# Adaptive-norm transformer block on eight cores: fused products a group earlier, an output product ahead of three weighings, the last one by head, expert weights scaled in unit 5

## The chip, the cores and the metric

The kernel runs on one Trainium2 chip, on 8 cores at once. Each core computes one of the 8 batch rows; the weights are the same on all. The metric is the device time in microseconds (us) of the slowest core.

## What is computed

Per core there is one batch row: x of 1024 tokens by 128 channels. The reference, cut to its core:

```python
h = _layernorm(x) * (1 + ca) + sa
# attention: 8 heads of 64, softmax over 1024 keys
qk = (h @ W_qk + b_qk).reshape(b, s, H, D_HEAD, 2);  q, k = qk[..., 0], qk[..., 1]
v = (h @ W_v + b_v).reshape(b, s, H, D_HEAD)
attn = softmax(einsum("bihd,bjhd->bhij", q, k) * scale)
o = einsum("bhij,bjhd->bihd", attn, v).reshape(b, s, V_DIM)
x = x + ga * (_layernorm(o @ W_out + b_out, ln_gamma, ln_beta) + h) * RSQRT2
h = _layernorm(x) * (1 + cb) + sb
# feed-forward: a linear product plus 2 of 8 low-rank experts (rank 4)
weights, idx = top_k(softmax(h @ gate_w.T), 2)
t = einsum("nd,nkdr->nkr", h, left[idx])
lora = sum(weights * einsum("nkr,nkro->nko", t, right[idx]))
x = x + gb * (h @ W_lin.T + b_lin + lora)
```

sa, ca, ga, sb, cb, gb are six vectors of 128 computed from a small conditioning vector.

## The kernel before

**Units and steps.** Attention runs in 8 units (0 to 7). A unit is one pair of heads for one half of the queries (512); the two halves are called half zero (q = 0) and half one (q = 1) in the code. Half zero is finished first. Each unit has 8 steps, one per tile of 128 keys, 64 steps in all, taken two at a time in 32 groups; a group is written (n, part), with unit n and part 0 to 3. LAST is 7. Every engine has its own list of instructions, written out by hand, and waits on semaphores; nothing is scheduled by a tool.

**A group on TensorE (PE).** `rows` gives scores for the row maxima of a later unit (L1176), then `columns` twice gives the transposed scores of two steps (L1204, with the maxima subtracted at L1213), then `rows` again, then small products put in by hand, then `weigh` for the two steps before (L1223, probabilities times v). Each product of `rows` and `columns` has 64 rows; the two heads of a pair lie in rows 0 to 63 and 64 to 127. In unit 7 there are no `rows` left.

**A group on the others.** VectorE (DVE) takes the row maxima (L835, one for each `rows`, and `rows` waits until the maxima before it are done), ScalarE (ACT) exponentiates each step (L577), GpSimd (POOL) adds up each unit's probabilities for the softmax denominators (`sum_step`, L479) and normalizes the output of units 0 to 5 (L445). The last two additions of unit 7 are on DVE (`late_sum`, L879).

**Output products.** `project(n)` (L1246) multiplies the normalized output oT of unit n by W_out into one bank of PSUM, `ps_misc`; `add_y(n)` (L872, DVE) adds that bank to y_acc. There is one oT and one `ps_misc`, so `normalize(6)` (L862, on DVE) waits for `project(5)`, and `project(6)` waits for `normalize(6)` and for `add_y(5)`. When `add_y(6)` is done, PE transposes y_acc (`y_turn(1, k)`, L1284), then weighs the last step, 63.

**Unit 7's own output product** is `late_project` (L1264): 8 products of 64 rows by 128 columns, for four token tiles and two heads, from the output that is not yet normalized, into a bank for each head. Each fp32 product is two records in the profile. `late_denominators(head)` (L1255, 4 products, 8 records) gives the denominators of one head, `late_inverse` (L1086) inverts them and `late_y(k, head)` (L887) scales and adds on DVE. On PE the order is: denominators of head 0, `late_project`, denominators of head 1. From the second head's `late_y` on, the rest of half one (layernorm, second layernorm, router, experts) is a chain on DVE.

**Fused products.** `fused(0, i)` (L1297) multiplies the second layernorm's input of half zero by linear, router and expert-left weights together. DVE reads the result in `read_router` (L943), takes the logits (L958, L960) and `read_linear` (L950).

**Expert weights.** `gated_weights(2)` (L808) multiplies the 128x512 right-hand expert weights by the gate, once, on DVE.

Of the kernel before, what the change touches and what calls it, by code (L numbers as in the profile page):

```python
# [57 lines left out]
def build_adaln(nc, x, w_qk, b_qk, w_v, b_v, w_out, vectors, w_fused, right, c_col, wmod, out):  # L58
# [31 lines left out]
    with ExitStack() as ctx:  # L90
# [575 lines left out]
        def _(dve):  # L666
# [214 lines left out]
            def late_y(k, head):  # L881

                y, i = ff[1].yn[:, k, :], head * IT + k
                if head == 0 and k == 0:
                    wait(dve, out_mm, NU)
                    wait(dve, y_rest_made, 1)
                own.did(V.scalar_tensor_tensor(out=y, in0=y_late[head][:, k * P:(k + 1) * P], scalar=late_rden[:, i:i + 1],  # L887
                                               in1=y, op0=ALU.mult, op1=ALU.add))
# [143 lines left out]
            for g in range(GROUPS):  # L1032
# [20 lines left out]
                if n == 4 and part in (0, 2, 3):  # L1053
                    gated_weights((0, 2, 3).index(part))
# [8 lines left out]
                if (n, part) == (LAST, 0):  # L1063
                    x2_norm(0)
                    for k in range(IT):
                        reciprocal(LAST - 1, k)
                    normalize(LAST - 1)
                if (n, part) == (LAST, 2):
                    add_y(LAST - 2)
                    for k in range(IT):  # L1070
                        read_router(0, k)
                    logits(0)
                    for k in range(IT):
                        read_linear(0, k)
            for t in range(POOL_LAST + 1, JT - 1):
                late_sum(t, slice(0, 2 * BANK))
# [39 lines left out]
        def _(pe):  # L1116
# [141 lines left out]
            def late_project():  # L1258

                wait(pe, o_copied, NU)  # L1260
                for k in range(IT):
                    for head in range(2):
                        at = head_rows(head)
                        mm = T.matmul(y_late[head][:, k * P:(k + 1) * P], o_sb[at, k * P:(k + 1) * P], wo_sb[at, UNITS[LAST][0], :], start=True, stop=True)  # L1264
# [139 lines left out]
            for g in range(GROUPS):  # L1404
# [35 lines left out]
                if part == 3 and n == LAST:  # L1440
                    pe.wait_ge(rden_made, 1)
                    for i in range(2):
                        fused(0, i)
                if part == 3 and n == 6:
# [48 lines left out]
                if (n, part) == (LAST, 3):  # L1493
                    pe.wait_ge(y_added, LAST - 1)
                    project(LAST - 1)
# [6 lines left out]
            late_project()  # L1502
            late_denominators(1)
            weighted_turn(0)
# [64 lines left out]
```

## Time and profile before

| | us |
|---|---|
| median of 3 runs | 222.55 (222.47 to 222.78) |
| the profiled execution | 222.37 |
| its span, first to last instruction, slowest core (core 6) | 220.6 |
| spans of the 8 cores | 219.4 to 220.6 |
| PE busy | 211.6 (96%) |
| POOL busy | 161.2 (73%) |
| DVE busy | 155.3 (70%) |
| ACT busy | 102.7 (47%) |

The chain that ended last is 84% PE and 10% DVE. PE is hardly ever idle in attention, so a microsecond is saved there only where PE waits, or where its list gets shorter. After some 204 us the chain is DVE's. The granted clock of PE was 1.00 in every stretch from 185 us to 218 us. All times of one instruction below are microseconds from the start of core 6's span.

### The profile page before, as it was taken

What the parts mean: (1) busy time and instruction counts of PE and PEld (TensorE: products, weight loads), DVE (VectorE), ACT (ScalarE), POOL (GpSimd) and SP (SyncE); (2) the same over time, 40 slices, a digit from 0 to 9 for tenths busy, and PEclk for the clock granted to TensorE, in tenths of its full rate; (3) what the DMA queues carried; (4) which work ended last, traced back from release to release, by engine and by line L of the source; (5) the groups of instructions that cost most, each with busy time, mean ns of one, the idle gap of its engine ahead of it and who ended that gap; (6) DMA issues with size and microseconds to landing.
All of it is one profiled execution on the core that took longest, in us unless ns stands there. A gap on an engine that the chain in (4) does not pass through costs nothing.

```text
span 220.6 us, 3476 instructions; the slowest of 8 cores (219.4 to 220.6 us)
## 1 busy us (share of the span) xinstructions
PE 211.6 (96%) x1230; PEld 113.6 (52%) x1230; DVE 155.3 (70%) x353; ACT 102.7 (47%) x147; POOL 161.2 (73%) x90
## 2 busy tenths in 40 slices
PE   7999998999999999999999999899999999999992
PEld 3575565555555554555445545454554435446642
DVE  0887877586586678557845978586767399178995
ACT  2575676544653645445435434453464336334210
POOL 4144726589689979887989799979989999992020
PEclk9999999999999999999999999999999999999997
DMA  5640000000001001000100010001000000000101
GB/s 132 161 93 4 0 0 0 3 1 1 0 18 33 0 1 39 13 0 0 39 13 0 5 46 2 0 12 41 0 3 25 25 0 3 0 0 1 51 0 48
DMA packets 6801, 4.48 MB, mean 20 GB/s; under 512 B 2760, under 2 KB 6272, under 8 KB 6784
## 3 DMA queue, kind: packets, MB, share of 16 engines
q1 hardware_dynamic: 6064, 4.12, 7.1%
q10 hardware_dynamic: 720, 0.14, 0.3%
q8 instruction: 10, 0.16, 0.3%
q14 instruction: 7, 0.06, 0.1%
HBM read 2.13 MB, written 0.52 MB: 12 GB/s over the span
## 4 chain that ended last, share of the span: by engine, by line
PE 84%; DVE 10%; issue 2%; ACT 2%; POOL 1%; DVEq 0%; POOLq 0%; ACTq 0%
PE psum L1223 25%; PE psum L1204 20%; PE psum L1176 10%; PE psum L1213 6%; PE psum L1324 3%; PE psum L1246 3%; PE psum L1131 3%; PE psum L1138 2%; PE psum L1235 2%; PE psum L1132 1%; PE psum L1329 1%; DVE mx L835 1%; DVE rightb L808 1%; DVE w_stage L887 1%; PE psum L1148 1%
## 5 line engine op out<-in xcount | busy, mean ns | idle before, releaser
L479 POOL TENSOR_TENSOR prob_sum<-prob_sum,probs 128x1024 f32<-128x1024 f32 x46 | 110.0, 2391 | 18.9 <-ACT probs L577 15.1
L835 DVE TENSOR_REDUCE mx<-psum 128x2 f32<-128x1024 f32 x64 | 78.0, 1224 | 34.9 <-PE psum L1176 34.8
L577 ACT ACTIVATE probs<-psum 128x1024 f32<-128x1024 f32 x64 | 63.1, 1024 | 61.6 <-PE psum L1213 61.5
L1223 PE MATMUL psum<-probs,v 128*64 128x512 f32 x256 | 62.2, 605 | 0.0
L1223 PEld LDWEIGHTS psum<-probs,v 128*64 128x64 f32 x256 | 15.4, 136 | 30.6 <-issue 24.4
L1176 PE MATMUL psum<-k_hi,q_hi 64*128 64x512 f32 x128 | 29.0, 450 | 0.9 <-DVE mx L835 0.6
L1204 PE MATMUL psum<-q_hi,k_hi 64*128 64x512 f32 x128 | 25.9, 400 | 0.0
L1204 PE MATMUL psum<-q_lo,k_hi 64*128 64x512 f32 x128 | 25.4, 391 | 0.0
L1213 PE MATMUL psum<-m_rows,minus 64*128 64x512 f32 x128 | 25.3, 388 | 0.0
L1204 PE MATMUL psum<-q_hi,k_lo 64*128 64x512 f32 x128 | 25.3, 388 | 0.0
L1176 PEld LDWEIGHTS psum<-k_hi,q_hi 64*128 64x128 f32 x128 | 12.0, 183 | 17.8 <-issue 13.6
L479 POOL TENSOR_TENSOR prob_sum<-probs 128x1024 f32<-128x1024 f32 x8 | 19.1, 2393 | 1.6 <-ACT probs L577 1.6
L1204 PEld LDWEIGHTS psum<-q_hi,k_hi 64*128 64x128 f32 x128 | 12.1, 185 | 4.4 <-issue 2.5
L1213 PEld LDWEIGHTS psum<-m_rows,minus 64*128 64x128 f32 x128 | 12.2, 184 | 2.7
L1204 PEld LDWEIGHTS psum<-q_hi,k_lo 64*128 64x128 f32 x128 | 12.2, 184 | 2.6
L1204 PEld LDWEIGHTS psum<-q_lo,k_hi 64*128 64x128 f32 x128 | 12.2, 184 | 2.4
L852 DVE RECIPROCAL den_inv<-den_sb 128x128 f32<-128x128 f32 x12 | 11.3, 943 | 0.0
L1324 PE MATMUL psum<-ident 128*128 128x512 f32 x16 | 9.8, 767 | 1.5 <-POOL ident L405 1.5
L468 POOL TENSOR_TENSOR w_stage<-w_stage,bc 128x512 f32<-128x512 f32 x1 | 1.3, 1264 | 13.0 <-DVE norm_rs L720 13.0
L419 POOL TENSOR_TENSOR w_lo<-w_stage,w_hi 128x256 fp32r<-128x256 f32 (+2 forms) x3 | 3.8, 1280 | 7.6 <-ACT w_hi L510 7.6
L550 ACT COPY o_sb<-psum 128x512 f32<-128x512 f32 x8 | 4.7, 587 | 9.2 <-PE psum L1223 7.3
L1131 PE MATMUL psum<-h_hi,w_hi 128*128 128x512 f32 x16 | 7.8, 485 | 1.0 <-ACT v L540 0.7
(230 smaller groups left out, 251.7 us busy)
## 6 DMA issues: line engine op xcount, KB each, us to landing
rden<-den_inv SPq DMA_DIRECT2D x48, 32.0 KB, 1.9
x_sb<-in_x SPq DMA_DIRECT2D x2, 256.0 KB, 4.8
wmod_sb<-in_wmod SPq DMA_DIRECT2D x1, 256.0 KB, 2.8
w_stage<-in_w_v SPq DMA_DIRECT2D x1, 256.0 KB, 3.1
wo_sb<-in_w_out SPq DMA_DIRECT2D x1, 256.0 KB, 3.7
out<-x2b SPq DMA_DIRECT2D x2, 128.0 KB, 1.8
out<-w_stage SPq DMA_DIRECT2D x2, 128.0 KB, 1.9
m_rows<-mT SPq DMA_DIRECT2D x14, 2.0 KB
```

The source lines that it names most:

```text
L479: G.tensor_tensor(total, so_far, probs[(n * JT + t) % RING][:], ALU.add).then_inc(summed, 1)
L550: A.copy(o_sb[:], ps_o).then_inc(o_copied, 1)
L577: A.activation(probs[j % RING][:], scores(j).rearrange("p k n -> p (k n)"), ACT.Exp, scale=SCALE).then_inc(exp_done, 1)
L835: V.tensor_reduce(mx2[:, i % 2, :, i // 2], rows_banks(r), AX, ALU.max).then_inc(rows_max, 1)
L852: V.reciprocal(den_inv[:, at], den_sb[:, at]).then_inc(inv_made, 1)
L1131: T.matmul(bank, weights(w_hi, p, k), h_hi[:, toks], start=True, stop=False)
L1176: mm = T.matmul(rows_banks(r)[:, head, :], q_hi[at, pair, q0:q0 + P], k_hi[at, pair, keys], start=True, stop=True)
L1204: T.matmul(banks[:, head, :], k_part[at, pair, keys], q_part[at, pair, toks], start=(i == 0), stop=False)
L1213: mm = T.matmul(banks[:, head, :], minus[at, :], m_rows[n % 2][at, :], start=False, stop=True)
L1223: mm = T.matmul(ps_o[head * DH:(head + 1) * DH, :], v[:, t, h * DH:(h + 1) * DH], probs[j % RING][:, head * BANK:(head + 1) * BANK], start ...
L1246: T.matmul(ps_misc, wo_sb[:, UNITS[n][0], :], oT[:], start=True, stop=True).then_inc(out_mm, 1)
L1324: T.matmul(bank, ident[:], over_tiles(ident[:]), start=True, stop=True)
```

## The change

Four edits, in the lists of DVE and PE:

1. `gated_weights(2)` goes from group (4, 3) to group (5, 0) on DVE.
2. `fused(0, 0)` and `fused(0, 1)` go from group (7, 3) to group (7, 2) on PE. On DVE in group (7, 2) the reads of the fused products now come first, then `normalize(6)` and `add_y(5)`, which stood ahead of them.
3. `project(6)` on PE goes from behind the weighings of steps 60 and 61 to ahead of them, so that three weighings (60, 61, 62) follow it.
4. `late_project` is split by head, and the second head's part goes behind the second head's denominators; `late_y` waits for each head's part.

```diff
             def late_y(k, head):
-                if head == 0 and k == 0:
-                    wait(dve, out_mm, NU)
+                if k == 0:
+                    wait(dve, out_mm, NU + head)
                     wait(dve, y_rest_made, 1)
...
-                if n == 4 and part in (0, 2, 3):
-                    gated_weights((0, 2, 3).index(part))
+                if n == 4 and part in (0, 2):
+                    gated_weights(part // 2)
+                if (n, part) == (5, 0):
+                    gated_weights(2)
...
                     for k in range(IT):
                         reciprocal(LAST - 1, k)
-                    normalize(LAST - 1)
                 if (n, part) == (LAST, 2):
-                    add_y(LAST - 2)
                     for k in range(IT):
                         read_router(0, k)
                     logits(0)
                     for k in range(IT):
                         read_linear(0, k)
+                    normalize(LAST - 1)
+                    add_y(LAST - 2)
...
-            def late_project():
+            def late_project(head):
 
                 wait(pe, o_copied, NU)
                 for k in range(IT):
-                    for head in range(2):
-                        at = head_rows(head)
-                        mm = T.matmul(y_late[head][:, k * P:(k + 1) * P], o_sb[at, k * P:(k + 1) * P], wo_sb[at, UNITS[LAST][0], :], start=True, stop=True)
+                    at = head_rows(head)
+                    mm = T.matmul(y_late[head][:, k * P:(k + 1) * P], o_sb[at, k * P:(k + 1) * P], wo_sb[at, UNITS[LAST][0], :], start=True, stop=True)
                 mm.then_inc(out_mm, 1)
...
-                if part == 3 and n == LAST:
+                if part == 2 and n == LAST:
                     pe.wait_ge(rden_made, 1)
                     for i in range(2):
                         fused(0, i)
+                if part == 3 and n == LAST:
+                    pe.wait_ge(y_added, LAST - 1)
+                    project(LAST - 1)
...
-                if (n, part) == (LAST, 3):
-                    pe.wait_ge(y_added, LAST - 1)
-                    project(LAST - 1)
             weigh(STEPS - 2)
...
             weigh(STEPS - 1)
             late_denominators(0)
-            late_project()
+            late_project(0)
             late_denominators(1)
+            late_project(1)
             weighted_turn(0)
```

DVE at the turn from unit 4 to unit 5 (L835 are the row maxima, L852 the reciprocals of unit 4's denominators), as one piece of the difference:

```order
 L804 COPY wfb<-wf 128x40
-L835 TENSOR_REDUCE mx<-psum 128x2 x2
+L835 TENSOR_REDUCE mx<-psum 128x2 x4
 L808 TENSOR_TENSOR rightb<-right_bd,bc 128x512
-L835 TENSOR_REDUCE mx<-psum 128x2 x3
+L835 TENSOR_REDUCE mx<-psum 128x2
 L852 RECIPROCAL den_inv<-den_sb 128x128
```

The scaling of the expert weights moves behind two more row maxima.

DVE in unit 7:

```order
 L856 RECIPROCAL rden<-den_sb 128x128 x4
-L862 TENSOR_TENSOR oT<-o_sb,rden 128x512
-L872 TENSOR_TENSOR y_acc<-psum,y_acc 128x512
 L943 SCALAR_TENSOR_TENSOR lt<-psum,norm_rs,shift_bias 128x40 x4
 L958 MAX top<-lt 128x8 x4
 L960 TENSOR_TENSOR lg<-lt,top 128x32
 L950 SCALAR_TENSOR_TENSOR x2b<-psum,norm_rs,x2b 128x128 x4
+L862 TENSOR_TENSOR oT<-o_sb,rden 128x512
+L872 TENSOR_TENSOR y_acc<-psum,y_acc 128x512
 L879 TENSOR_TENSOR prob_sum<-prob_sum,probs 128x1024
```

The normalization of unit 6 and the addition of unit 5's product now stand between the reads of the fused products and the last sums.

PE from the columns of step 63 on, before (L1246 is `project(6)`, L1297 `fused`, L1264 `late_project`):

```order
L1213 MATMUL psum<-m_rows,minus 128x512 x2
L1297 MATMUL psum<-wfb,h2T 128x168 x4
L1223 MATMUL psum<-probs,v 64x512 x4
L1246 MATMUL psum<-oT,wo_sb 128x512
L1223 MATMUL psum<-probs,v 64x512 x2
L1284 MATMUL psum<-ident,y_acc 128x128 x4
L1223 MATMUL psum<-probs,v 64x512 x2
L1255 MATMUL psum<-ones,prob_sum 128x64 x4
L1264 MATMUL psum<-wo_sb,o_sb 128x128 x8
L1255 MATMUL psum<-ones,prob_sum 128x64 x4
L1302 MATMUL psum<-ident,tw 128x128
```

The same place in the changed kernel, whose lines are one or two higher:

```order
L1215 MATMUL psum<-m_rows,minus 128x512 x2
L1248 MATMUL psum<-oT,wo_sb 128x512
L1225 MATMUL psum<-probs,v 64x512 x6
L1285 MATMUL psum<-ident,y_acc 128x128 x4
L1225 MATMUL psum<-probs,v 64x512 x2
L1257 MATMUL psum<-ones,prob_sum 128x64 x4
L1265 MATMUL psum<-wo_sb,o_sb 128x128 x4
L1257 MATMUL psum<-ones,prob_sum 128x64 x4
L1265 MATMUL psum<-wo_sb,o_sb 128x128 x4
L1303 MATMUL psum<-ident,tw 128x128
```

The fused products are gone from here (they now stand between the columns of step 61 and the weighing of step 58), the output product is ahead of six weighing products instead of two, and the eight products of the last output product are four and four.

## Rows read from the trace of the kernel before

**Rows 1.** Chain that ended last, 202 to 205 us: start, us, engine and line
```profile
203.27 1.13 DVE w_stage L887 x4
...
204.52 0.61 DVE w_stage L887 x2
```

**Rows 2.** PE's timeline, groups (4, 0) and (5, 0): start, us, line, operands, records
```profile
115.79 0.51 PE L1176 MATMUL psum<-k_hi,q_hi 64*128 64x512 f32 x2
...
118.30 1.08 PE L1223 MATMUL psum<-probs,v 128*64 128x512 f32 x4
...
136.00 0.51 PE L1176 MATMUL psum<-k_hi,q_hi 64*128 64x512 f32 x2
...
138.93 0.49 PE L1176 MATMUL psum<-k_hi,q_hi 64*128 64x512 f32 x2 [0.58 <-DVE mx L835]
139.35 1.08 PE L1223 MATMUL psum<-probs,v 128*64 128x512 f32 x4
```

**Rows 3.** DVE's timeline around the scaling of the expert weights
```profile
119.56 0.53 DVE L802 TENSOR_TENSOR wfb<-wf,bc 128x128 f32<-128x128 f32 x1
...
135.39 2.26 DVE L808 TENSOR_TENSOR rightb<-right_bd,bc 128x512 f32<-128x512 f32 x1
...
142.33 1.23 DVE L835 TENSOR_REDUCE mx<-psum 128x2 f32<-128x1024 f32 x1 [1.64 <-PE psum L1176]
```

**Rows 4.** POOL's timeline around it, each instruction by itself
```profile
134.73 2.37 POOL L479 TENSOR_TENSOR prob_sum<-prob_sum,probs 128x1024 f32<-128x1024 f32 x1
...
137.25 2.64 POOL L479 TENSOR_TENSOR prob_sum<-prob_sum,probs 128x1024 f32<-128x1024 f32 x1
...
139.84 1.27 POOL L445 TENSOR_TENSOR oT<-o_sb,rden 128x512 f32<-128x512 f32 x1
```

**Rows 5.** PE's timeline, end of unit 7, [idle before <- releaser]
```profile
190.74 1.12 PE L1246 MATMUL psum<-oT,wo_sb 128*128 128x512 f32 x2
...
193.83 1.41 PE L1297 MATMUL psum<-wfb,h2T 128*128 128x168 f32 x8
195.17 1.94 PE L1223 MATMUL psum<-probs,v 128*64 128x512 f32 x8
197.04 1.13 PE L1246 MATMUL psum<-oT,wo_sb 128*128 128x512 f32 x2
198.09 1.08 PE L1223 MATMUL psum<-probs,v 128*64 128x512 f32 x4
199.37 0.66 PE L1284 MATMUL psum<-ident,y_acc 128*128 128x128 f32 x4 [0.20 <-DVE y_acc L872]
```

**Rows 6.** DVE's timeline, same stretch
```profile
192.00 0.82 DVE L862 TENSOR_TENSOR oT<-o_sb,rden 128x512 f32<-128x512 f32 x1 [4.74 <-PE psum L1246]
192.74 0.68 DVE L872 TENSOR_TENSOR y_acc<-psum,y_acc 128x512 f32<-128x512 f32 x1
194.71 1.00 DVE L943 SCALAR_TENSOR_TENSOR lt<-psum,norm_rs,shift_bias 128x40 f32<-128x40 f32 x4 [1.29 <-PE psum L1297]
```

**Rows 7.** POOL's timeline, same stretch, each instruction by itself
```profile
189.92 2.35 POOL L479 TENSOR_TENSOR prob_sum<-prob_sum,probs 128x1024 f32<-128x1024 f32 x1
...
192.41 2.64 POOL L479 TENSOR_TENSOR prob_sum<-prob_sum,probs 128x1024 f32<-128x1024 f32 x1
```

**Rows 8.** PE's timeline, last output product and later
```profile
200.97 1.10 PE L1255 MATMUL psum<-ones,prob_sum 128*128 128x64 f32 x8
202.00 1.16 PE L1264 MATMUL psum<-wo_sb,o_sb 64*128 64x128 f32 x16
203.09 1.10 PE L1255 MATMUL psum<-ones,prob_sum 128*128 128x64 f32 x8
...
211.98 2.74 PE L1324 MATMUL psum<-ident 128*128 128x512 f32 x6
...
216.66 1.13 PE L1319 MATMUL psum<-rightb,twT 128*128 128x128 f32 x8 [0.45 <-ACT twT L568]
```

**Rows 9.** DVE's timeline, the first reads of half one's fused products
```profile
212.77 0.76 DVE L943 SCALAR_TENSOR_TENSOR lt<-psum,norm_rs,shift_bias 128x40 f32<-128x40 f32 x4
```

## Prediction, written before the changed kernel ran

> **What bounds the kernel.** I read the page's chain first: 84% of it is PE, and its last 16 us are DVE's. In attention, then, only a wait of PE or a shorter list for it can save time, and in the tail only what lets DVE start the second head's `late_y` (L887, at 204.52 us [rows 1]) earlier, since from there DVE runs nearly without a gap to the end. I then read who waited for whom on PE: two waits after the start-up lie on attention's path, one in group (5, 0) [rows 2] and one ahead of the transposes of y_acc [rows 5]. Last I laid POOL's timeline beside DVE's for every DVE instruction that the change moves, because some of them take far longer than their size. All times are on the clock of the kernel before, core 6, so a shift is a difference on that clock.
>
> **How DVE and POOL meet.** The scaling of the expert weights (L808, 512 elements) takes 2.26 us from 135.39 [rows 3], the normalization L862, also 512 elements, 0.82 us from 192.00 [rows 6]. Both read two operands from SBUF. The POOL sum that runs beside the first started at 134.73, took 2.37 and ended at 137.10; L808 ended at 137.65, 0.55 later. The POOL sum beside the second ran from 189.92 to 192.27; L862 ended at 192.82, again 0.55 later [rows 4, 7]. So the instruction waits until POOL's current one ends and then needs 0.55 us. POOL's next one, in turn, is stretched: 2.64 instead of 2.37 us in both places. L872 reads one operand from PSUM and takes 0.68 us beside a running POOL sum [rows 6]; it does not wait.
>
> The Trainium skill, SBUF — State Buffer, section "Who interferes with whom", says that a DVE instruction with two SBUF inputs and a GpSimd instruction that reads SBUF exclude each other for whole instructions, whoever came first. The trace agrees, with the two 0.55 above. If DVE were merely slowed beside POOL, as L808's 2.26 us alone could be read, a normalization in POOL's way would take 2.26 us wherever it starts; by that reading the moved one below ends at 195.62 instead of 195.33, and the sum is 0.3 us larger.
>
> **1. Expert weights, a gain of 0.84 us.** From the group's first `rows` to its first `weigh` an undisturbed group takes 118.30 - 115.79 = 2.51 us, group (5, 0) takes 139.35 - 136.00 = 3.35 [rows 2]. PE's second `rows` waits there for a row maximum that stands behind L808 on DVE; it costs 0.84 us, in full on the path. After the change L808 stands behind both maxima of group (5, 0). In the undisturbed group the instruction at that place (L802) starts 119.56 - 115.79 = 3.77 us after the first `rows` [rows 2, 3], so L808 is ready at 139.77. POOL's sum from 137.25 is no longer stretched and ends near 139.6, its normalization (1.27 us [rows 4]) runs to 140.85, and L808 ends at 140.85 + 0.55 = 141.40. The next maximum could start at 142.33 [rows 3] less 0.84, that is 141.49. So nobody waits for L808: its cover is the idle time of DVE ahead of that maximum, 1.64 us. If the cover were not enough, with the whole 2.26 us from 139.77, the maximum would start 0.54 late, and since about 0.4 of that is slack ahead of PE's second `rows`, 0.2 us would be given back. Bounds for this part: a gain of 0.84, or of 0.6; I take 0.84, since the POOL rows carry it.
>
> **2. Fused products a group earlier: no PE time, but two DVE instructions move with them.** PE does the same 193.83 to 195.17, 1.34 us [rows 5], before `project(5)` instead of behind the last columns. Its input is copied a group earlier still, and the reciprocals stand ahead of that, so it doesn't wait. But `project(5)` starts 1.34 later, at 192.08. L862 started 192.00 - 190.74 = 1.26 us after the start of `project(5)` [rows 5, 6], so `normalize(6)` can now start at 193.34. DVE is also free only then: it reads the fused products from 0.88 us after their start (194.71 - 193.83), that is from 189.8, and its logits subtraction, with two SBUF inputs, may have to sit out POOL's sum until 192.3, with 1.1 us of `read_linear` behind it.
>
> Here is the price. POOL's last sum now starts at 192.41 and, no longer stretched, ends at 192.41 + 2.37 = 194.78 [rows 7]. A normalization that is ready at 193.34 sits in the middle of it, where the one of before was ready 0.27 us ahead of a boundary. It ends at 194.78 + 0.55 = 195.33, 2.5 us later than before (192.82). `add_y(5)` starts 0.08 earlier than that (as 192.74 against 192.82) and takes 0.68: done at 195.93.
>
> **3. `project(6)` ahead of the weighings.** PE comes to it at 195.17, and it needs both L862 and `add_y(5)`: it starts at 195.98, after a new wait of 0.81 us. Behind it in PE's list are the weighings of steps 60, 61 and 62 and all that follows; they wait too, although their inputs are there. The product takes 197.04 to 198.09, 1.05 us, and the three weighings 1.87 + 0.94 (half of the 1.87 of two) = 2.81 [rows 5]. The transposes start at 195.98 + 1.05 + 2.81 = 199.84. Before they started at 199.37, of which 199.37 - 198.09 - 0.94 = 0.34 was the wait for `add_y(6)`. That wait goes (`add_y(6)` is done near 198.2: product done near 197.1, one late sum held up by a POOL instruction of 1.27 us until 196.5, twice 0.55 for its own 1024 elements, 0.68), but 0.81 comes: **+0.47** in all. Without the new wait it would be -0.34; these are the bounds of this part, and I take the upper end because ready time and boundary are 1.4 us apart.
>
> **4. The last output product by head.** Before, its 16 records (8 products, two heads alternating) take 1.09 us to the next block, 202.00 to 203.09, hardly longer than the 8 records of four products of 128 rows (200.97 to 202.00; L1319's take 1.13 with their end) [rows 8]: the two heads lie in different rows of the array and run in pairs. By head there is no partner. Each half is then 8 records one behind the other, as L1319's with their 128 columns, and takes the 1.09 us that the whole block took. So the first head's half ends no sooner after its start than before. `late_y` of head 1 now waits for the second half and not for `late_inverse`. `late_y` of head 0 started 203.27 - 202.00 = 1.27 us after the block's start [rows 1, 8]; the same behind the second half gives, from 202.00: first half 1.09, denominators of head 1 1.03 (as 200.97 to 202.00), second half until it is read 1.27, that is 205.39 against 204.52: **+0.87**. If a half cost half a block (0.44 saved in each) this part would be about 0. I take 0.87: if records of one head could follow each other twice as fast, L1319's, which are of the same number and length, would take half of 1.13.
>
> **What is late next.** PE's list behind this place is about 0.3 us later than DVE's. The first reader is `fused(1)`: its last record was followed by the next block at 211.98, and DVE came to it at 212.77 [rows 8, 9]. With 0.3 us for that record to end and be seen, 0.5 us of cover remain for 0.3: no cost. It costs what is over 0.5 if PE slips further.
>
> **Sum.** -0.84 + 0.47 + 0.87 = **+0.50 us**. The profiled execution took 222.37, which makes 222.87; against the median 222.55, 0.18 above it, it makes **223.05**.
>
> **Rivals.**
> - *The normalization is not held up* (another phase of POOL, or `normalize(6)` slips in ahead of the last sum). It decides at 192.41, the boundary, against ready at 193.34. Then -0.84 - 0.34 + 0.87 = -0.31: 222.25. For it: nothing in rows; against it: three instructions that ended 0.55 after a boundary or were held to one. Chance 0.10.
> - *The heads don't need each other*: each half takes half a block. Then -0.84 + 0.47 + 0 = -0.37: 222.2. Against it: 8 records of 128 columns take 1.13 us whatever their rows. Chance 0.06.
> - *Faster, both of these*: -0.84 - 0.34 = -1.18, 221.35, what the edits would give if only the named waits changed. Its place is the stretch from 193 to 196 us, and it decides there: PE starts `project(6)` without a gap. Chance 0.07.
> - *Slower: L808's wait stays.* L808 waits for two POOL instructions and the maximum behind it holds up PE in group (5, 1) as it did in (5, 0). The gain of 0.84 shrinks to 0.2 or less: 223.6 to 223.9. Against it: 1.64 us idle at that place. Chance 0.08.
>
> **Numbers.** The forecast case has 0.66; within it I allow 0.25 us either way, for the edges of waits that I took from one core. Low end 222.15 takes in the first two rivals, high end 223.6 part of the last. About 0.2% (0.45 us) is what a measurement of this kernel can tell from no change, and the forecast lies just outside. Of its 0.66 some 0.46 are over that line; with the last rival, slower has 0.54. Within 0.2%: the rest of the forecast case and most of the first two rivals, 0.34. Faster: 0.12.
>
> **What would show it.** In the changed profile: no wait of PE in group (5, 0), and L808 some 1.6 us long; L862 near 2 us long, ending 0.5 us after a POOL sum, and a gap of 0.8 us on PE ahead of the output product that follows the last columns; PE's transposes without a wait; L1265 in two groups of 8 records, each 1.0 to 1.1 us; `late_y` of head 1 waiting on PE and starting 1.35 - 0.84 = 0.5 us later than before. It is wrong if L862 is short, if L1265's halves are half as long, or if group (5, 1) shows a wait of PE.

## The result, and the profile after

| | before | changed |
|---|---|---|
| median of 7 runs each, us | 222.78 (222.16 to 223.38) | 224.53 (223.08 to 225.06) |
| ratio (95% interval) | | 1.0068 (1.0037 to 1.0099) |
| profiled execution, us | 222.37 | 224.79 |
| its span, slowest core, us | 220.6 | 223.0 |

The changed kernel is slower by about 1.5 us (0.8 to 2.2). The forecast was 223.05 with a range of 222.15 to 223.6, so its sign was right and its size was not. A few runs, in which a whole die (four cores) was slower at a lower clock, stand in no median or ratio below. The first view is the list of cores, in the profile of the changed kernel:

```profile
core 1: 220.0 us, clock 1.000
...
core 4: 223.0 us, clock 0.992
core 5: 220.5 us, clock 1.000
core 6: 220.4 us, clock 1.000
core 7: 223.0 us, clock 0.992
```

Core 1 is undisturbed and 3.0 us shorter than the two that set the time. So two questions stand apart: what the edits did on every core, and what happened on cores 4 and 7.

**On every core.** PE's timeline on core 1: group (5, 0), then the end of unit 7 (the columns are as in [rows 5]; L1178 is `rows`, L1225 `weigh`, L1298 `fused`, L1248 an output product, L1285 the transposes, L1257 the denominators, L1265 `late_project`):

```profile
135.01 0.51 PE L1178 MATMUL psum<-k_hi,q_hi 64*128 64x512 f32 x2
...
137.16 0.42 PE L1178 MATMUL psum<-k_hi,q_hi 64*128 64x512 f32 x2
137.51 1.94 PE L1225 MATMUL psum<-probs,v 128*64 128x512 f32 x8
...
187.06 1.41 PE L1298 MATMUL psum<-wfb,h2T 128*128 128x168 f32 x8
188.39 1.94 PE L1225 MATMUL psum<-probs,v 128*64 128x512 f32 x8
190.26 1.13 PE L1248 MATMUL psum<-oT,wo_sb 128*128 128x512 f32 x2
191.31 0.50 PE L1206 MATMUL psum<-q_hi,k_hi 64*128 64x512 f32 x2
...
194.20 1.12 PE L1248 MATMUL psum<-oT,wo_sb 128*128 128x512 f32 x2 [0.77 <-DVE y_acc L872]
195.26 2.79 PE L1225 MATMUL psum<-probs,v 128*64 128x512 f32 x12
197.98 0.66 PE L1285 MATMUL psum<-ident,y_acc 128*128 128x128 f32 x4
...
199.58 1.10 PE L1257 MATMUL psum<-ones,prob_sum 128*128 128x64 f32 x8
200.61 1.16 PE L1265 MATMUL psum<-wo_sb,o_sb 64*128 64x128 f32 x8
201.70 1.10 PE L1257 MATMUL psum<-ones,prob_sum 128*128 128x64 f32 x8
202.73 1.16 PE L1265 MATMUL psum<-wo_sb,o_sb 64*128 64x128 f32 x8
...
204.59 0.67 PE L1314 MATMUL psum<-yn,ident 128*128 128x256 f32 x2 [0.45 <-ACT twT L568]
```

The wait in group (5, 0) of [rows 2] is gone. A wait of 0.77 us stands ahead of the output product that now precedes six weighing products, the transposes of [rows 5] no longer wait, and each half of L1265 has 8 records and takes 1.16 us, as long as the 16 records of [rows 8]. DVE's timeline on the same core answers to [rows 3, 6] and [rows 1]:

```profile
138.77 1.65 DVE L808 TENSOR_TENSOR rightb<-right_bd,bc 128x512 f32<-128x512 f32 x1
...
189.37 1.15 DVE L960 TENSOR_TENSOR lg<-lt,top 128x32 f32<-128x32 f32 x1
190.44 1.11 DVE L950 SCALAR_TENSOR_TENSOR x2b<-psum,norm_rs,x2b 128x128 f32<-128x128 f32 x4
191.52 2.02 DVE L862 TENSOR_TENSOR oT<-o_sb,rden 128x512 f32<-128x512 f32 x1
193.47 0.68 DVE L872 TENSOR_TENSOR y_acc<-psum,y_acc 128x512 f32<-128x512 f32 x1
...
203.98 0.61 DVE L887 SCALAR_TENSOR_TENSOR w_stage<-psum,late_rden,w_stage 128x128 f32<-128x128 f32 x2 [0.91 <-DVE late_rden L1088]
```

And POOL's timeline, same core, against [rows 4, 7]:

```profile
138.59 1.28 POOL L445 TENSOR_TENSOR oT<-o_sb,rden 128x512 f32<-128x512 f32 x1
...
190.61 2.38 POOL L479 TENSOR_TENSOR prob_sum<-prob_sum,probs 128x1024 f32<-128x1024 f32 x1
```

POOL's last sum ended at 192.99 and L862 at 193.54, again 0.55 later. L862 was ready at 191.52, in the middle of the sum. L808 ended 0.55 after POOL's normalization (139.87 and 140.42). The wait that the profile gives for L887 is named after the reciprocal that L887 also needs; that was done at 203.07, 0.91 us before L887 began, so it was PE's second half of L1265 that came last. The chain of waits on this core says so: PE L1265 to 203.08, then L887 at 203.98.

I cut the path into stretches between single records; "columns of step n" is the first record of that step's subtraction of the maxima (L1213, L1215 in the changed kernel). Each length is the same on all 8 cores within 0.05 us, except where the table says otherwise (us):

| from, to | before | changed |
|---|---|---|
| columns of step 36 to columns of step 46 (holds group (5, 0)) | 26.69 | 25.83 |
| to columns of step 62 | 38.88 | 40.23 |
| to the transposes of y_acc | 6.78 | 5.87 |
| to the second head's `late_y` | 5.15 | 6.00 |
| to the first read of half one's fused products | 8.25 | 8.25, on core 4 9.21 |
| to the first of the experts' last four sums | 4.44 | 4.44, on core 4 4.56 |

-0.86, then +1.35 - 0.91 = +0.44 (the fused products and what follows them), then +0.85: together +0.43 us. The prediction had -0.84 + 0.47 + 0.87 = +0.50.

**On cores 4 and 7.** Core 4 lost time at two places. Its x landed late, DVE's first instruction on it against core 1's at 3.58:

```profile
6.27 0.87 DVE L673 BATCH_NORM_STATS2 norm_x_st<-x_sb 128x6 f32<-128x128 f32 x4 [5.34 <-DMA x_sb<-in_x]
```

By the first `columns` it was 1.83 us behind core 1 (31.58 against 29.75), ahead of anything that was changed. The other place is behind the second half of L1265. Core 4 in stretches of 1 us: busy shares of PE, weight loads, DVE, ACT and POOL, then the granted clock:

```profile
205.00:206.00 1.00, 1.00 (x9) 0.77 (x7) 0.10 (x2) 0.00 (x0) 0.00 (x0) 1.00 0.00 0
206.00:207.00 1.00, 0.55 (x2) 0.50 (x2) 1.00 (x5) 0.27 (x1) 0.00 (x0) 0.77 0.00 0
207.00:208.00 1.00, 1.00 (x4) 0.73 (x3) 0.97 (x6) 0.00 (x0) 0.00 (x0) 0.50 0.06 16
...
209.00:210.00 1.00, 1.00 (x3) 0.80 (x3) 0.97 (x8) 0.00 (x0) 0.00 (x0) 0.53 0.00 0
210.00:211.00 1.00, 1.00 (x5) 0.59 (x4) 0.93 (x5) 0.72 (x3) 0.00 (x0) 1.00 0.00 0
```

For over 3 us TensorE ran at its lower level, 1.2 instead of 2.4 GHz, and core 4's timeline shows the price on the chain of the last stage (core 1's row for the same two records is above, 0.67):

```profile
206.53 1.19 PE L1314 MATMUL psum<-yn,ident 128*128 128x256 f32 x2 [0.45 <-ACT twT L568]
```

By the table that is 0.96 + 0.12 = 1.08 us. On core 1 the clock stayed at 1.00 there, and in the profile of before it was 1.00 from 204 to 213 us on all 8 cores. Core 7 had its low clock at another place, long before any edit:

```profile
11.00:12.00 1.00, 0.68 (x3) 0.55 (x3) 0.97 (x3) 0.90 (x5) 0.12 (x1) 0.59 0.53 102
12.00:13.00 1.00, 1.00 (x4) 0.81 (x3) 1.00 (x3) 0.73 (x2) 0.17 (x1) 0.50 0.95 229
```

The time is that of the slowest of 8 cores, so a loss that falls on one of them now and then counts in full when it does. A profile is one execution; for the other runs there is the mean clock of each core. Below, a run *has a low-clock core* when one of its cores has a mean of 0.992 or less. This doesn't tell the tail from the start. Of the 7 runs of the changed kernel 4 have one, 224.53 to 225.06; the other three took 223.08, 223.83 and 223.90.

### The profile page after: what moved, and what is told of

Read it like the earlier page. It is cut to its first block, busy times and chain, and to the rows that moved or that the text cites. A ratio compares the mean times of both kernels' runs of the same rounds, so it can differ in the third digit from the quotient of the medians.

```text
span 223.0 us, 3477 instructions; the slowest of 8 cores (220.0 to 223.0 us)
## 1 busy us (share of the span) xinstructions
PE 212.8 (95%) x1230; PEld 115.0 (52%) x1230; DVE 158.4 (71%) x353; ACT 102.4 (46%) x147; POOL 161.9 (73%) x90
## 4 chain that ended last, share of the span: by engine, by line
PE 71%; POOL 13%; DVE 8%; issue 3%; DMA 2%; ACT 2%; DVEq 0%; POOLq 0%; ACTq 0%
PE psum L1225 22%; PE psum L1206 16%; POOL prob_sum L479 11%; PE psum L1178 9%; PE psum L1215 5%; PE psum L1133 3%; DMA x_sb<-in_x 2%; PE psum L1248 2%; PE psum L1140 2%; PE psum L1134 2%; PE psum L1237 2%; PE psum L1330 1%; PE psum L1150 1%; PE psum L1257 1%; ACT h_hi L517 1%
## 5 line engine op out<-in xcount | busy, mean ns | idle before, releaser
L835 DVE TENSOR_REDUCE mx<-psum 128x2 f32<-128x1024 f32 x64 | 78.0, 1224 | 34.3 <-PE psum L1178 34.0
L1225 PE MATMUL psum<-probs,v 128*64 128x512 f32 x256 | 62.0, 605 | 0.0
L1225 PEld LDWEIGHTS psum<-probs,v 128*64 128x64 f32 x256 | 15.5, 136 | 30.9 <-issue 24.5
L1178 PE MATMUL psum<-k_hi,q_hi 64*128 64x512 f32 x128 | 28.8, 449 | 0.3
L1215 PE MATMUL psum<-m_rows,minus 64*128 64x512 f32 x128 | 25.2, 388 | 0.0
L479 POOL TENSOR_TENSOR prob_sum<-probs 128x1024 f32<-128x1024 f32 x8 | 19.6, 2454 | 1.6 <-ACT probs L577 1.6
L1178 PEld LDWEIGHTS psum<-k_hi,q_hi 64*128 64x128 f32 x128 | 11.9, 183 | 17.0 <-issue 12.6
L1215 PEld LDWEIGHTS psum<-m_rows,minus 64*128 64x128 f32 x128 | 12.1, 184 | 2.8
L852 DVE RECIPROCAL den_inv<-den_sb 128x128 f32<-128x128 f32 x12 | 11.3, 943 | 0.0
L1325 PE MATMUL psum<-ident 128*128 128x512 f32 x16 | 8.7, 694 | 1.5 <-POOL ident L405 1.5
L1133 PE MATMUL psum<-h_hi,w_hi 128*128 128x512 f32 x16 | 8.3, 517 | 1.0 <-ACT v L540 0.7
```

The lines of the kernel that those rows point to most:

```text
L479: G.tensor_tensor(total, so_far, probs[(n * JT + t) % RING][:], ALU.add).then_inc(summed, 1)
L835: V.tensor_reduce(mx2[:, i % 2, :, i // 2], rows_banks(r), AX, ALU.max).then_inc(rows_max, 1)
L852: V.reciprocal(den_inv[:, at], den_sb[:, at]).then_inc(inv_made, 1)
L1133: T.matmul(bank, weights(w_hi, p, k), h_hi[:, toks], start=True, stop=False)
L1178: mm = T.matmul(rows_banks(r)[:, head, :], q_hi[at, pair, q0:q0 + P], k_hi[at, pair, keys], start=True, stop=True)
L1215: mm = T.matmul(banks[:, head, :], minus[at, :], m_rows[n % 2][at, :], start=False, stop=True)
```

## The experiments

### The edits one by one

**again** is the changed kernel once more. **paired** is the changed kernel with the fourth edit undone: one `late_project` for both heads, ahead of the second head's denominators. **only_heads** is the kernel before with the fourth edit alone, **only_weights** with the first alone.

> The changed kernel once more, timed in five rounds, since its first median lay 1.75 us above the kernel before while its stages on undisturbed cores add up to +0.43 us only. Theory A (the stages are all): the per-stage shifts are the same on every core (group (4,3) to (5,2) -0.86, end of columns to transposes of y_acc -0.91 beside +1.35 for the fused products that moved into the stage ahead, transposes to the second head's late_y +0.85), and the median is 0.4 to 0.5 us above the kernel before; the rest of the first result was cores that started late. Theory B (the tail's clock): one core or more of a run shows the granted clock of PE fallen to its lower level behind the last output product, which cost that core about 1 us in the first profile; then the median is again 1 to 2 us above.

> The changed kernel with the last output product as before, both heads in one block. If the halves by head cost what the trace of the changed kernel shows, the second head's late_y starts 0.85 us earlier than in the changed kernel on every core, and the kernel is 0.4 us faster than the kernel before (-0.86 + 0.44 = -0.42). Theory A: 0.4 faster than before. Theory B: the half-filled products also bring the clock down in the tail, so here the clock stays up, and the gap to the changed kernel is more than 0.85 us, up to 2.

> The kernel before with the last output product split by head, and nothing else of the change. Theory A: +0.85 us against the kernel before, all of it between the transposes of y_acc and the second head's late_y. Theory B: +0.85 and in some runs another 1 us for a slowest core whose clock fell in the tail: +1 to +2. If records of one head could follow each other faster, it would be 0 or a gain.

> The kernel before with the scaling of the expert weights in group (5,0), and nothing else of the change. Both theories: -0.85 us, no wait of PE left in group (5,0), and the scaling takes 1.65 us instead of 2.26 because it then waits for a shorter POOL instruction. If the wait only moved to group (5,1): within 0.2 us of the kernel before.

The kernel before took 222.93 here (29 runs). The last column counts runs with a low-clock core.

| kernel | median, us (runs) | ratio (95%) | stretches, us, against before | low-clock runs |
|---|---|---|---|---|
| again | 223.31 (12) | 1.0019 (0.9997 to 1.0041) | +0.43 | 3 of 12 |
| paired | 222.68 (12) | 0.9989 (0.9966 to 1.0012) | -0.42 | 2 of 12 |
| only_heads | 225.06 (7) | 1.0087 (1.0057 to 1.0118) | +0.85 | 5 of 7 |
| only_weights | 222.09 (12) | 0.9954 (0.9931 to 0.9976) | -0.86 | 0 of 12 |

In the stretches each edit has the size that the sum gave it, and they add up: `paired` has 5.15 us ahead of `late_y` and `only_heads` 6.00. The times agree with the stretches, with one exception: `only_heads` is 2.1 us slower where its stretches say 0.85. (The intervals of `again` and `paired` include no change, so their times alone would not show it.) And the changed kernel, run 12 times more, is slower by 0.38 us, inside the prediction's range. In the profile of **again** core 3 fell to the lower clock at the same place as core 4 above (9.21 us for the last stretch but one). The kernels with an excess over their stretches have the last output product by head, and in the changed kernel the excess comes and goes.

### The late normalization

Is the wait ahead of `project(6)` the work of the second edit, of the third, or of both? **only_fused** is the kernel before with the second edit alone:

```diff
-                    normalize(LAST - 1)
                 if (n, part) == (LAST, 2):
-                    add_y(LAST - 2)
                     for k in range(IT):
                         read_router(0, k)
...
                         read_linear(0, k)
+                    normalize(LAST - 1)
+                    add_y(LAST - 2)
...
-                if part == 3 and n == LAST:
+                if part == 2 and n == LAST:
                     pe.wait_ge(rden_made, 1)
```

> The kernel before with the fused products a group earlier and the order of DVE that goes with it, and nothing else: the output product stays behind the weighings of steps 60 and 61, the weights and the last product as before. The normalization of unit 6 then waits for POOL's sum as in the changed kernel (about 2 us long, ending 2.5 us later than before), but PE comes to the output product 1.87 us later than in the changed kernel, so nobody waits for it. The reads are off DVE by then, so add_y(6) is done as soon as its product is, and the transposes' wait of 0.34 us goes: -0.3 us against the kernel before (columns to transposes 5.1 us). Then it was the third edit, the product ahead of the weighings, that turned the late normalization into a wait of PE. If the moved reads alone cost PE something, the time is that of the kernel before or above.

Measured: 222.61 (11 runs) against 222.88 (16), ratio 0.9987 (0.9977 to 0.9996); no low-clock runs. The stretches are 40.22, 5.18 and 5.19, together -0.22 us. DVE's timeline on core 1 of `only_fused` has the same late normalization:

```profile
193.17 2.00 DVE L862 TENSOR_TENSOR oT<-o_sb,rden 128x512 f32<-128x512 f32 x1
195.10 0.68 DVE L872 TENSOR_TENSOR y_acc<-psum,y_acc 128x512 f32<-128x512 f32 x1
```

and PE's has no wait, since `project(6)` comes only at 196.88, behind two weighings:

```profile
195.02 1.94 PE L1223 MATMUL psum<-probs,v 128*64 128x512 f32 x8
196.88 1.12 PE L1246 MATMUL psum<-oT,wo_sb 128*128 128x512 f32 x2
```

**weights_product** is the kernel before with the first edit and with `project(6)` ahead of the three weighings; fused products and DVE's order stay.

> The kernel before with the scaling in group (5,0) and the output product ahead of three weighings, but the fused products where they were and the last product in pairs. The reads of the fused products, two late sums and add_y(6) are then as late on DVE as before, so the transposes wait about 0.3 us for add_y(6) as before, only nearer to it: 0 for the moved product, -0.86 in all. If the moved product alone were worth something, up to -0.34 more. No wait at the output product: its normalization ended 2.4 us earlier.

Measured: 222.03 (9 runs), ratio 0.9956 (0.9937 to 0.9975), as good as `only_weights`. The product's move alone is worth nothing (6.79 against 6.78), because PE then waits for `add_y(6)` ahead of the transposes. PE's timeline, core 1:

```profile
197.66 0.65 PE L1286 MATMUL psum<-ident,y_acc 128*128 128x128 f32 x4 [0.55 <-DVE y_acc L872]
```

So neither edit alone has the new wait; both together have it. Two kernels take the cause of it away. **sum_halved** is the changed kernel with POOL's last sum of unit 7 in two instructions of 512 columns, so that DVE finds a boundary in the middle:

```diff
+                if (n, t) == (LAST, POOL_LAST):
+                    for at in (slice(0, BANK), slice(BANK, 2 * BANK)):
+                        add = G.tensor_tensor(total[:, at], so_far[:, at], probs[(n * JT + t) % RING][:, at], ALU.add)
+                    add.then_inc(summed, 1)
+                    return
```

> The changed kernel with POOL's last sum of unit 7 in two instructions of 512 columns instead of one of 1024. Theory P (the normalization of unit 6 waits until POOL's current instruction ends, then needs 0.55 us): it now waits only for the first half, ends some 1.1 us earlier, add_y(5) is done before PE comes to the output product, PE's wait of 0.77 us there goes, and the stretch from the columns of step 62 to the transposes of y_acc is 5.1 us instead of 5.87. About 0.8 us less than the changed kernel, 0.35 less than the kernel before. Rival theory S (DVE is merely slowed beside POOL, or the wait comes from the later project(5) alone): the instruction's length changes nothing, 5.87 stays, the time is that of the changed kernel.

Measured: PE's wait is gone and the stretch to the transposes is 5.03 us. L862 (here L867) takes 0.91 us where it took 2.02:

```profile
191.89 0.91 DVE L867 TENSOR_TENSOR oT<-o_sb,rden 128x512 f32<-128x512 f32 x1
```

By its stretches this kernel is 0.41 us faster than the kernel before. Its time is 223.47 (12 runs) against 222.93 (29), ratio 1.0022 (1.0006 to 1.0039), 0.5 us slower. Here the excess is at its largest, and the next part takes it up.

**product_first_paired** is `paired` with `project(5)` on PE ahead of the fused products, and `normalize(6)` and `add_y(5)` on DVE ahead of their reads:

```diff
                 if part == 2 and n == LAST:
+                    pe.wait_ge(h2_made, 2)
+                    project(LAST - 2)
                     pe.wait_ge(rden_made, 1)
                     for i in range(2):
                         fused(0, i)
...
```

> The version that both readings point to: the changed kernel with project(5) ahead of the fused products (and the normalization of unit 6 and add_y(5) ahead of the reads on DVE again), and the last output product with both heads in pairs. Theory P: the normalization is ready at the same place in POOL's sums as in the kernel before, 2.4 us ahead of need, so PE has no wait at the output product (5.1 us from columns to transposes); together with the scaling of the expert weights -0.86 - 0.34 = -1.2 us against the kernel before. If the reads, which now stand behind the normalization, make add_y(6) late, the transposes wait and the gain is -0.9 or less.

Measured: **221.27** (7 runs) against 222.93, ratio 0.9915 (0.9889 to 0.9940), the best of all kernels here. PE's timeline on core 1:

```profile
187.65 1.13 PE L1248 MATMUL psum<-oT,wo_sb 128*128 128x512 f32 x2
188.61 1.30 PE L1299 MATMUL psum<-wfb,h2T 128*128 128x168 f32 x8
189.84 1.94 PE L1225 MATMUL psum<-probs,v 128*64 128x512 f32 x8
...
193.75 1.12 PE L1248 MATMUL psum<-oT,wo_sb 128*128 128x512 f32 x2
194.81 2.79 PE L1225 MATMUL psum<-probs,v 128*64 128x512 f32 x12
197.53 0.66 PE L1286 MATMUL psum<-ident,y_acc 128*128 128x128 f32 x4
```

Neither the product nor the transposes wait. The reason that the expectation gave did not hold, though: the normalization did not find the place in POOL's sums that it had in the kernel before (0.82 us). DVE's timeline, core 1:

```profile
188.91 2.69 DVE L862 TENSOR_TENSOR oT<-o_sb,rden 128x512 f32<-128x512 f32 x1 [2.90 <-PE psum L1248]
```

It takes 2.69 us, 2.69 to 2.73 on the other cores, longer than in the changed kernel. It costs nothing because it ends at 191.60, and `project(6)` comes only at 193.75. The stretches are -1.45 us where -1.2 was expected. A part of the rest stands in the rows: the product takes 0.96 us to the next block instead of 1.05 (190.26 to 191.31 above), the fused products 1.23 instead of 1.33. The first pair of numbers in a row of PE, as `128*64`, says how many rows and columns of the array a product uses; I call it the form. The product now has a block of its own form, `128*128`, behind it, and the fused products have one ahead, where both had other forms (`64*128`, `128*64`) on both sides. The Trainium skill, TensorEngine Tiling (Array Packing), section "Key Properties", says that a change of the tiling mode drains TensorE; the trace agrees, with 0.1 us for a change.

### What one head's product costs

**heads_full** is `only_heads`, but each product runs over all 128 rows, with the other head's rows of W_out set to zero (the result is the same; the two copies of W_out, which ScalarE makes in group (2, 2), are not shown):

```diff
-                    mm = T.matmul(y_late[head][:, k * P:(k + 1) * P], o_sb[at, k * P:(k + 1) * P], wo_sb[at, UNITS[LAST][0], :], start=True, stop=True)
+                    mm = T.matmul(y_late[head][:, k * P:(k + 1) * P], o_sb[:, k * P:(k + 1) * P], wo_one[head][:], start=True, stop=True)
```

> The kernel before with the last output product by head, as in only_heads, but each product over all 128 rows, with the other head's rows of W_out zero (two copies made on ScalarE in group (2,2), where it is idle). The same number of records at the same spacing. Time of undisturbed cores: as only_heads, +0.85 us. Theory B1 (half-filled products bring the clock down in the tail): cores with a mean granted clock of 0.992 are as rare as in the kernel before, and the median is +0.9. Theory B2 (it is the order, a longer wait of DVE and a later block of other products, that does it): they are as frequent as in only_heads, 5 runs of 7, median +1.5 to 2.

Measured: 223.31 (12 runs) against 222.93, ratio 1.0010 (0.9991 to 1.0030); 5.53 us to `late_y`, +0.38 and not +0.85; no low-clock runs in 12. PE's timeline, core 1 (L1271 is the product):

```profile
199.75 1.10 PE L1263 MATMUL psum<-ones,prob_sum 128*128 128x64 f32 x8
200.69 1.11 PE L1271 MATMUL psum<-wo_one,o_sb 128*128 128x128 f32 x8
201.63 1.00 PE L1263 MATMUL psum<-ones,prob_sum 128*128 128x64 f32 x8
202.47 1.11 PE L1271 MATMUL psum<-wo_one,o_sb 128*128 128x128 f32 x8
```

A half takes 0.94 us to the next block instead of 1.09, the denominators between the halves 0.84 instead of 1.03. So of the 0.85 us about half is that 8 records of one head are not shorter than 16 of two. The other half (0.47) went with the 64-row form; the changes between forms, which the split adds, are about enough for it at the 0.1 us for each that was seen above.

### The clock

What makes the clock fall behind L1265? One theory: half the array's rows stand idle in those blocks, although PE is busy (9.86 of the 10 us from 196 to 206 on core 4 of the changed kernel, with 0.45 us idle just before the fall, as in the kernels where the clock stays up). The rival: it is only when they run, or chance. **heads_filled** is `only_heads` with a partner for each product, from the other head's rows into a bank that nobody reads (work is added, none is left out); **only_heads_again** is its partner in the same comparison.

```diff
                 for k in range(IT):
-                    at = head_rows(head)
+                    other, at = head_rows(1 - head), head_rows(head)
+                    T.matmul((warm_bank, psum[:, 2, :])[head][:, k * P:(k + 1) * P], o_sb[other, k * P:(k + 1) * P], wo_sb[other, UNITS[LAST][0], :], start=True, stop=True)
                     mm = T.matmul(y_late[head][:, k * P:(k + 1) * P], o_sb[at, k * P:(k + 1) * P], wo_sb[at, UNITS[LAST][0], :], start=True, stop=True)
```

> As only_heads, but beside each product of one head's rows stands a product of the other head's rows into a bank that nobody reads, so that both halves of the array's rows work; the blocks take the same time as in only_heads. Undisturbed cores: +0.85 us, as only_heads. If half-filled rows bring the clock down in the tail (B1), no more cores at a mean clock of 0.992 than in the kernel before and a median of +0.9; if it is the later end of these blocks (B2), as many as in only_heads and +1.5 to 2.

> only_heads once more, beside heads_filled on the same chip, to compare how often a core's clock falls: B1 and B2 both say in about half of the runs or more, median +1 to +2.

**halved_filled** is `sum_halved` with the same partners. **halved_full_late** is `sum_halved` with the 128-row products of `heads_full`, one unused product more ahead of each half, so that they are no sooner done. **halved_paired** is `sum_halved` with the last output product in one block again.

> sum_halved, whose every timed run had cores at a mean granted clock of 0.992 and whose profile shows the clock fall behind the last output product on two cores (1.08 us each), with a partner of the other head's rows beside each product of that block, written to banks nobody reads. The same times of all blocks. B1 (rows half in use in those blocks bring the clock down): no more such cores than in the kernel before, slowest core about 1 us less than sum_halved's, near 222.6. B2 (not the rows, but that these blocks make the stretch end later): cores at 0.992 in every run again, 223.5.

> sum_halved with the last product by head over all 128 rows (the other head's rows of W_out zero), and one more product of 128 rows and columns ahead of each half, into a bank nobody reads, so that the second half ends as late as in sum_halved within 0.1 us. B1: no more cores at 0.992 than in the kernel before. B2: they are in every run.

> sum_halved with the last product in one block, both heads in pairs. The second head's late_y 0.85 us earlier; -1.2 us against the kernel before on undisturbed cores (-0.86 - 0.34). Both B1 and B2: no more cores at 0.992 than in the kernel before, so in the slowest core about 1.9 us less than sum_halved: 221.6. If the clock still falls in every run, neither the half-filled rows nor the later end is its cause, but what stands ahead of them.

| kernel | rows in use in L1265's blocks | median, us (runs) | ratio (95%) | to `late_y`, us | low-clock runs |
|---|---|---|---|---|---|
| only_heads | 64 | 225.06 (7) | 1.0087 (1.0057 to 1.0118) | 6.00 | 5 of 7 |
| only_heads_again | 64 | 224.47 (6) | 1.0065 (1.0043 to 1.0086) | 6.00 | 3 of 6 |
| heads_filled | 128 | 224.11 (6) | 1.0065 (1.0039 to 1.0090) | 6.02 | 2 of 6 |
| sum_halved | 64 | 223.47 (12) | 1.0022 (1.0006 to 1.0039) | 6.00 | 12 of 12 |
| halved_filled | 128 | 222.91 (10) | 0.9972 (0.9938 to 1.0006) | 6.02 | 1 of 10 |
| halved_full_late | 128 | 222.57 (10) | 0.9976 (0.9942 to 1.0009) | 5.97 | 1 of 10 |
| halved_paired | 128 | 222.01 (8) | 0.9947 (0.9909 to 0.9985) | 5.2 | 3 of 8 |

The kernel before had a low-clock core in 12 of 98 runs. The last three rows stand against 223.24 (24 runs), the four above them in the order of the table against 222.93, 222.88, 222.88 and 222.93. `halved_paired` is 1.2 us faster than the kernel before, what its stretches say. Its three low-clock runs had 0.987 to 0.989 on such a core. One of them is its profile, where the low clock of that core stands at 11 to 15 us; the loss there is ahead of the tail.

In the profile of `sum_halved` two cores fell, 1 and 6, both with 9.22 us instead of 8.25. Core 1 in stretches of 1 us:

```profile
204.00:205.00 1.00, 0.68 (x5) 0.36 (x3) 0.49 (x2) 0.27 (x1) 0.00 (x0) 1.00 0.00 0
205.00:206.00 1.00, 0.88 (x3) 0.80 (x4) 1.00 (x6) 0.00 (x0) 0.00 (x0) 0.77 0.06 16
206.00:207.00 1.00, 1.00 (x4) 0.72 (x4) 0.93 (x9) 0.00 (x0) 0.00 (x0) 0.50 0.00 0
```

The same stretches of core 1 of `halved_filled`, whose blocks end at nearly the same time:

```profile
204.00:205.00 1.00, 0.55 (x6) 0.29 (x3) 0.72 (x3) 0.27 (x1) 0.00 (x0) 1.00 0.00 0
205.00:206.00 1.00, 1.00 (x5) 0.90 (x6) 1.00 (x6) 0.00 (x0) 0.00 (x0) 1.00 0.00 0
206.00:207.00 1.00, 1.00 (x5) 0.77 (x5) 0.93 (x8) 0.06 (x1) 0.00 (x0) 1.00 0.00 0
```

12 of 12 against 1 of 10 and 1 of 10, with the blocks equally long: for `sum_halved` the empty half of the array is a cause, and the place of these blocks in time alone is not. In its 12 runs 33 of the 96 cores have a mean of 0.992 or less, in the kernel before 12 of 784. One reserve: `sum_halved` ran in another comparison, on another chip, than the two kernels that it is held against. Measured against the kernel before on its own chip it is 0.54 us slower, `halved_filled` 0.33 faster, with stretches of -0.41 and -0.39; and the kernel before had low-clock runs on both chips, 4 of 29 and 5 of 24, so the chips themselves don't look that different. What also stays open is why the clock fell in every run of `sum_halved` and in at most 7 of 19 of the changed kernel, whose blocks are the same and 0.8 us later. For `only_heads` it isn't settled. 8 of 13 runs against 2 of 6 points the same way, but too weakly; the medians in one comparison are 0.36 us apart, and `heads_filled` too is 1.2 us slower than the kernel before where its stretches say 0.87. I have no profile of it with a fall in the tail: in that of `only_heads_again` the low clock of the slowest core stood at 11 to 15 us, like core 7's above.

## Why the prediction was right or wrong

**Expert weights.** Right: -0.86 for -0.84. L808 started 3.76 us after the group's first `rows` (3.77 was worked out) and took 1.65 us. Nobody waited for it, so the cover was enough and the rival that its wait stays has fallen.

**Fused products and the product ahead of the weighings.** Right, +0.44 for +0.47. L862 was ready 1.26 us after `project(5)` began, as in [rows 5, 6], met POOL's sum in the middle and took 2.02 us (1.99 was worked out). PE's new wait is 0.77 us instead of 0.81, and the transposes' old one is gone. `sum_halved` shows the cause: with a boundary in the middle of that sum L862 takes 0.91 us and the wait is gone. The rival that the normalization is not held up has fallen; the runs add that the late normalization costs nothing by itself (`only_fused`), only with `project(6)` moved towards it.

**The last output product by head.** Right in size, +0.85 for +0.87, and half right in its reason. The prediction said that 8 records of one head take as long as 16 of two. That holds. But it took L1319's 1.13 us, 128-row products, as proof that the rows don't matter, and `heads_full` shows that they do: with 128 rows a half and the denominators are 0.34 us shorter together, as the changes of form between them go. I had the bound from the block in the 64-row form and took it, so the sum didn't suffer.

**What is late next.** Right: the stretch to the first read of half one's fused products is 8.25 us before and after, on a core at full clock.

**The sum.** +0.43 measured in the stretches for +0.50. What failed is the step from there to the time, "The profiled execution took 222.37, which makes 222.87; against the median 222.55 ... 223.05". It took one core's path for the program's, with the clock of the profile before, 1.00 in every stretch of the tail. The fourth edit made blocks that leave half the array empty, and behind such blocks the clock of a core now and then falls to 1.2 GHz for some 3 us, which cost 1.08 us in a stage where DVE and PE take turns. That the empty half is a cause was tested on `sum_halved`; for the changed kernel it is carried over from there, as its two profiles show the fall at the same place on one core each. Without such a core the changed kernel's runs have a median of 223.2 (12 of its 19 runs, this measurement and `again` together), 0.15 from the forecast; with one it is 224.78 (7 runs). The first seven runs had four of the latter, the next twelve three. A smaller part of the miss is the base: beside the changed kernel the kernel before took 222.78 and not 222.55, 0.23 of the 1.48 us. No rival had the clock in it, and the "0.25 us either way" covered the edges of waits alone. The chances don't add up either: 0.66 and the four rivals' 0.10, 0.06, 0.07 and 0.08 make 0.97.

**Open.** How much of the first median is the clock in the tail and how much cores that start late: of the two slowest cores of the one profile, one had both and one only a slow start. Late starts are in every kernel here, also in that of before.

## What to carry to other kernels

Before moving an instruction between engines that exclude each other, work out where in the other's instruction it will be ready; a wait on a boundary is harmless until its reader moves ahead of it, so two edits that are each worth something or nothing can cost together, and the cure may be one instruction cut in two or one product moved. Products that use half the array's rows belong in pairs: here a block split by half got no shorter and added changes of form, and in one kernel the empty half brought the clock down behind it. And where the time is that of the slowest of eight cores, add the sum up on one core, and then ask what a rare loss on any of them does to the range.

## What the runs showed of the hardware

- The granted clock fell from 2.4 to 1.2 GHz on some cores behind blocks of 64-row products for one head, though PE had been busy for 9.86 of the 10 us before. 12 of 12 runs of `sum_halved` have a core with a mean of 0.992 or less (its profile shows the fall there on two), 1 of 10 with the other half filled by unused products. Filling cost 0.02 us in the stretches (6.02 against 6.00 us).
- A change of form between blocks of PE (`128*128`, `64*128`, `128*64`) costs some 0.1 us: the output product takes 0.96 or 1.05 us, the fused products 1.23 or 1.33, with one change less or more, the denominators 0.84 with no change beside them and 1.03 with one on both sides.
- The logits' subtraction L960, 32 elements with two operands from SBUF, took 0.19 us in the kernel before and 1.15 in the changed one, where it ended at 190.52, 0.06 us behind a POOL sum.
